# Expert weights and the initial gathered rows sent in twelve transfers behind the scores of two attention sites, in an eight-core stack of four decoder blocks

## What was changed

The two transfers of four experts each become eight of one expert each (512 KB). The first two still go out at once behind layer 1's last `ffn_down`; each further one waits for one more stream's scores, of site 4 for pieces 2 to 5 and of site 5 for pieces 6 and 7. The transfer that fills `xs` becomes four of a quarter each, behind the scores of the four streams of site 5. The counts that TensorE and GpSimd wait for follow. SyncE issues all twelve in this order; nothing that an engine computes is changed.

```diff
@@ TensorE @@
                     if kind == "weights":
-                        pe.wait_ge(part_in[step[1]], 4 * 16 if step[1] == 1 else 16)
+                        pe.wait_ge(part_in[step[1]], 16 if step[1] in (0, 2, 3) else 4 * 16)
@@ GpSimd @@
                         if s == 0:
-                            pool.wait_ge(zeros_in, 16)
+                            pool.wait_ge(zeros_in, NS * 16)
@@ SyncE @@
                 ring.wait_filled(sp, ("ffn_down", 1, NU - 1))
-                for k in (4, 5):
-                    lo, hi = W_PARTS[k], W_PARTS[k + 1] if k + 1 < len(W_PARTS) else W_N
+                rest = no_rows.shape[0] // NS
+                for piece in range(NE):
+                    if piece > 1:
+                        sp.wait_ge(scores_done, NU * 4 + 2 * (piece - 1))
+                    lo = W_AT[f"up_e{piece}"][0]
+                    hi = W_AT[f"up_e{piece + 1}"][0] if piece + 1 < NE else W_N
                     to = W_PARTS[1] + lo - W_KEPT
-                    sp.dma_start(w_sb[:, to:to + hi - lo], weights[:, lo:hi]).then_inc(part_in[k], 16)
-
-                sp.dma_start(xs[:, :], no_rows[:, :]).then_inc(zeros_in, 16)
+                    sp.dma_start(w_sb[:, to:to + hi - lo], weights[:, lo:hi]).then_inc(part_in[4 + piece // 4], 16)
+                for piece in range(NS):
+                    sp.wait_ge(scores_done, NU * 5 + 2 * (piece + 1))
+                    sp.dma_start(xs[piece * rest:(piece + 1) * rest, :], no_rows[piece * rest:(piece + 1) * rest, :])\
+                        .then_inc(zeros_in, 16)
```

## The computation

```python
def block(x, ctx, layer):                        # layers 0, 1, 2; norms before or after by layer
    x = norm(x + mha(x, x, causal=True))
    x = norm(x + mha(x, ctx, causal=False))
    return norm(x + act(x @ up) @ down)
...
def _fuse_moe(x, ln_g, ln_b, rw, rb, fc1_w, fc1_b, fc2_w, fc2_b):      # layer 3
    h = _ln(x, ln_g, ln_b)
    logits = h @ rw.T + rb
    vals, idx = jax.lax.top_k(logits, K)         # K = 2 of E = 8
    gates = jax.nn.softmax(vals, axis=-1)
    N = x.shape[0] * x.shape[1]
    hf = h.reshape(N, D)
    h1 = jax.nn.gelu(jnp.einsum('nd,efd->enf', hf, fc1_w) + fc1_b[:, None, :], approximate=False)
    eo = jnp.einsum('enf,edf->end', h1, fc2_w) + fc2_b[:, None, :]
    gathered = eo[idx_f, jnp.arange(N)[:, None], :]
    return x + (gathered * gates_f[..., None]).sum(axis=1).reshape(x.shape)
```

## Baseline

| | before |
|---|---|
| time, median of 3 runs | 595.82 us (594.76 to 597.15) |
| the profiled execution: time, span | 593.41 us, 591.6 us |
| spans of the 8 cores | 591.6, 591.4, 580.4, 577.2, 588.3, 587.9, 589.5, 589.9 us |
| mean granted clock of the 8 cores | 0.967, 0.967, 0.997, 1.000, 0.991, 0.988, 0.987, 0.988 |
| TensorE matmuls busy | 547.7 us, 93% of the span |
| VectorE, ScalarE, GpSimd busy | 435.7, 337.8, 246.9 us |
| DMA | 22.32 MB, mean 38 GB/s |

### Its profile

The page is one execution under the profiler, slowest core; times in us unless marked ns, Lnnn a source line. Parts: engine busy times, 40 slices in busy tenths (PEclk is TensorE's granted clock), DMA queues, the critical chain, the costliest instruction groups (busy, mean ns, idle before and its releaser), DMA issues. The chain is left out here.

```text
span 591.6 us, 18816 instructions; the slowest of 8 cores (577.2 to 591.6 us)
## 1 busy us (share of the span) xinstructions
PE 547.7 (93%) x7449; PEld 423.5 (72%) x7456; DVE 435.7 (74%) x1081; ACT 337.8 (57%) x703; POOL 246.9 (42%) x354
## 2 busy tenths in 40 slices
PE   4899789999999999999998799999989988999997
PEld 3566557677788778769786566788667776867676
DVE  3998988888877786868748778976788998145543
ACT  2487775653454436435344456778888855455542
POOL 0145663541012120232779855758544536313330
PEclk9999999999999999999999989999999999888887
DMA  7343102000020000000004800000000000302103
GB/s 211 100 108 143 38 3 90 3 2 2 2 61 5 1 3 2 3 2 2 1 2 161 214 2 3 2 2 3 3 2 3 3 3 28 61 20 54 43 28 90
DMA packets 11285, 22.32 MB, mean 38 GB/s; under 512 B 2472, under 2 KB 9008, under 8 KB 10272
## 3 DMA queue, kind: packets, MB, share of 16 engines
q1 hardware_dynamic: 10208, 19.05, 11.5%
q0 software_dynamic: 992, 2.06, 1.1%
HBM read 18.52 MB, written 3.88 MB: 38 GB/s over the span
## 5 line engine op out<-in xcount | busy, mean ns | idle before, releaser
L1697 POOL TENSOR_SCALAR rstd<-stat 128x2 f32<-128x2 f32 x52 | 11.9, 229 | 215.5 <-DVE stat L1274 214.8
L1144 ACT ACTIVATE pT<-work 128x512 f32<-128x512 f32 x128 | 69.0, 596 | 53.5 <-PE work L864 52.7
L1409 DVE TENSOR_REDUCE top<-sc 128x16 f32<-128x1024 f32 x64 | 76.3, 1216 | 8.5 <-PE sc L842 5.4
L1422 DVE TENSOR_TENSOR probs<-sc,top 128x1024 f32<-128x1024 f32 x64 | 77.4, 1214 | 1.0 <-PE work L864 0.6
L1135 ACT ACTIVATE probs<-probs 128x1024 f32<-128x1024 f32 x64 | 66.9, 1055 | 12.9 <-DVE probs L1422 12.6
L864 PE MATMUL work<-const,probs 128*128 128x128 f32 x512 | 67.9, 276 | 4.3 <-ACT probs L1135 4.2
L1721 POOL TENSOR_SCALAR rows_out<-raw,stat,rstd 128x128 f32<-128x128 f32 x88 | 70.5, 811 | 2.4
L864 PEld LDWEIGHTS work<-const,probs 128*128 128x128 f32 x512 | 56.2, 141 | 11.7 <-ACT probs L1135 6.6
L757 PE MATMUL work<-hT,w_sb 128*128 128x256 f32 x192 | 48.2, 383 | 0.0
L1325 DVE TENSOR_SCALAR keys<-work,col 128x256 f32<-128x256 f32 x64 | 30.7, 482 | 22.9 <-PE work L757 22.8
L931 PE MATMUL work<-w_sb,attT 128*128 128x128 f32 x320 | 46.0, 283 | 0.8 <-DVE att L1455 0.4
(11 more groups left out here) (192 smaller groups left out, 1178.2 us busy)
## 6 DMA issues: line engine op xcount, KB each, us to landing
w_sb<-weights SPq DMA_DIRECT2D x3, 2048.0 KB, 8.4
w_sb<-weights SPq DMA_DIRECT2D x2, 1024.0 KB, 9.1
row<-rows SPq DMA_DIRECT2D x1, 1344.0 KB, 8.4
w_sb<-weights SPq DMA_DIRECT2D x1, 1280.0 KB, 5.5
xs<-no_rows SPq DMA_DIRECT2D x1, 1263.5 KB, 22.5
c_tok<-xs SPq DMA_DIRECT2D x19, 66.5 KB, 1.9
probs<-ys SPq DMA_DIRECT2D x3, 256.0 KB, 3.7
w_sb<-weights SPq DMA_DIRECT2D x1, 516.0 KB, 4.2
```

The costliest lines, as they stand in the source:

```text
L1144: nc.scalar.activation(pT[:, u % 2, 4 * half:4 * half + 4, :], bank, ACT.Copy)\
L1409: nc.vector.tensor_reduce(top[:, u % 2, :].rearrange("p (g j) -> p g j", g=RG), shift_operands(u)[0], X_AXIS, ALU.max).then_inc(max_done, 1)
L1422: nc.vector.tensor_tensor(probs4, S4, top4, ALU.subtract).then_inc(scores_read, 1)
```

## Measured

The kernel needs nearly the same time, 0.39% less.

| | before | after |
|---|---|---|
| median of 35 runs each | 594.76 us | 592.28 us |
| lowest | 590.96 us | 589.60 us |
| profiled execution: time, span | 593.41 us, 591.6 us | 592.45 us, 590.6 us |

The ratio is 0.9961, with a 95% interval of 0.9946 to 0.9976: about 2.3 us less (0.0039 x 594.76), clear of the noise. The ratio itself lies within half a per cent of 1; the far end of its interval, 0.54%, lies just outside.

What follows compares the result with a forecast made beforehand. TensorE was taken as the bound, busy 93% at site 4's start. Removing 3.2 us of stop and 1.6 us of lower clock saves about 4.8 us on core 0, nearer 2.5 us overall: 593.3 us, range 588.5 to 598.5.

Steps and rivals of the forecast that it cites:

- The cause: Start of site 4: TensorE stops 3.24 us inside a matmul group, its instructions arriving late because their queue shares the DMA engines.
- The sum on core 0: Site 4, core 0: removing the 3.2 us stop and 1.6 us of lower clock saves together about 4.8 us.
- The share that reaches the end: End of the kernel, slowest core: of core 0's gain, between 1.7 and 4.8 us remains, nearer to 2.5 us.
- What has to be spread out: Start of site 4: leaving 1 MB there and sending the rest in pieces of 512 KB or less removes the stop.
- Pieces at their new places: Later places: a piece landing in 3.4 us should not starve instructions; waits for data stay met, no new TensorE wait.
- The way to a slower kernel: Last stage: clock 0.82 instead of 0.84 costs 2.7 us; with one or two new 1.5 us stops, 599 us; slower 0.14.

## Afterwards

### Why the prediction was right, and where it read too much into the burst

The forecast was 593.3 us, some 2.5 us less than before and about as likely within half a per cent (0.44) as faster by more (0.42). Measured were 592.28 us against 594.76 us, ratio 0.9961 (0.9946 to 0.9976), or 2.3 us less.

- **The cause.** The prediction took TensorE's stop of 3.24 us at site 4 for instructions that arrive late behind the burst of the three transfers (two of 2,048 KB of weights, one of 1,263.5 KB of rows). That is the main cause of the measured gain. On core 0 the 16 KB block of instructions that TensorE ran out of began 21.4 us after the first issue of the burst, and 14.2 us after it with the change; before the change TensorE went on 1.4 us behind its landing. On the eight cores the stop is the longer the later this block landed: 4.34 us at 23.5 us, 0.78 us at 19.8 us, none at 19.0 us. With 4.2 MB more in the burst, all of it written to DRAM, core 0 stopped for 9.5 us in all, and the kernel took 605.23 us in one run where the kernel before took 594.4 us.
- **The sum on core 0.** Forecast: 3.2 us of stop and 1.6 us of lower clock, 4.8 us. Measured from the first issue of the burst to a fixed group of site 5: 53.1 us before, 48.4 us after, 4.7 us less, of which the stop is 3.2 us and the lower clock 1.4 us.
- **The share that reaches the end.** Forecast: between 1.7 and 4.8 us, nearer to 2.5 us, since core 7 had no stop and still ended only 1.7 us before core 0. The mean of the eight cores in that stretch fell from 50.7 to 48.4 us, by 2.3 us, and the kernel's time by as much. That the forecast came so close is in part luck. The 1.7 us are the difference of two other losses, and no run ties either to the burst: core 0 had a clock of 0.84 in its last stage in that one execution (core 2, whose stop at site 4 was the longest, had 0.99), while cores 4 to 7 had a stop of 3 to 8 us near 500 us in both kernels. After the change the slowest core was always one of cores 4 to 7, and in the traced execution before it these lost only 0.5 us on average in the stretch. How much they lost there in other executions on that chip isn't known. On the second chip the die with the late stop was 2.5 us shorter with the rows alone held (587.6 against 590.1 us), so there the gain does reach the slowest cores.
- **What has to be spread out.** Here the prediction went too far: it laid the gain to leaving 1 MB at the place and sending the rest in pieces of 512 KB or less. 1.6 MB went out at once even so, and 2.1 MB within 6 us. With both weight transfers at once as before and only the rows' 1.3 MB held back, the stretch was 48.4 us on every core and the kernel took 590.71 and 591.26 us beside 594.4 us: the whole gain. With all twelve pieces sent at once the stops were back (1.05 to 2.42 us on six cores) and the stretch took 50.0 us. Neither the cutting up of the transfers nor the waits in front of the weights gave anything there that this one wait doesn't.
- **Pieces at their new places.** The prediction had them harmless and the later waits met. No core shows a stop by issue from 318 to 392 us, and the stretch is the same 48.4 us on all eight cores though six more pieces travel in it. But the margin is not the 100 us and more that it gave for the weights: TensorE's waits for them stand in site 5. On core 0 the last packet of weights ended at 364.2 us, and the next scores behind these waits began at 371.6 us, so 7 us is the most that was left.
- **The way to a slower kernel.** It was that TensorE without its pause is granted less in the last stage. The slowest core after the change had a clock of 0.95 from 480 to 592 us, core 0 before 0.84; nothing of it is seen.

What stays open is what in the burst holds the block up. Two things are excluded as its condition. Long packets are not needed: with the twelve pieces at once they were at most 20,216 bytes where the kernel before has 40,432, and with the burst enlarged they were 16,384 bytes until after the first stop, which came all the same. The rows are not needed either, since in that run they started only after it. Two explanations are left. One is that the burst simply has to be over in time: it ended 18.7 to 23.3 us after its first issue before the change, 13.0 to 16.4 us with the rows held, and a block had to land by about 19 us. The other is that traffic from DRAM to DRAM, as the rows and the added copy are, holds a block up more than traffic from DRAM to SBUF: with the rows first the first block began 11.2 to 12.7 us after the first issue, with 4.2 MB of weights alone 7.1 to 10.2 us. No run varies the two apart.

The Trainium skill, DMA: Bandwidth & Descriptors, section "Queues, rings and completion order", has each DMA engine take turns between its queues, a whole packet at a time, where a packet is a bundle of typically 9 to 17 descriptors. No run here shows how the packets in the trace, of which one took 0.76 us for 16,384 bytes of weights and 3.0 us for 40,432 bytes of rows in the median, make up such a bundle. The cause of the late stop on one die wasn't looked for either.

### What to carry to other kernels

A transfer that nobody waits for can still stop an engine, if its burst stands between the engine and its next instructions. Look for idle time released by issue in the middle of a group of like instructions, under a stretch of full DMA, and compare it with the landings on the queue that brings instructions. A wait in front of one transfer may then do what twelve pieces do: here the 1.3 MB at the end of the burst were enough. Where the metric is the slowest of many cores, measure the mended stretch on each core between two fixed instructions: here that gave 48.4 us on eight cores, while the totals of those cores lay 15 us apart.

### What was not expected of the hardware

- TensorE runs only a few us ahead of its instruction transfers. Counted from the first issue of the burst, the block landed at 15.0 to 15.5 us undisturbed, and TensorE ran dry at 20.4 to 20.5 us. It goes on 1.3 to 1.5 us behind a landing, so the block must land by about 19 us: some 3.5 to 4 us of slack. Landings at 18.9 and 19.0 us cost nothing, one at 19.8 us cost 0.78 us.
- A burst of 4.2 MB of weights that lasted 12 to 15 us cost nothing, one of 5.5 MB in 18 to 22 us up to 5.6 us on a core (core 2, 53.95 - 48.4), and one of 9.7 MB in 42 to 46 us 8.4 to 14.0 us (56.8 and 62.4 less 48.4).
- Late instructions aren't always named "issue": with the rows sent first, four cores stood for 0.5 to 1.1 us in front of the same group and the profile named VectorE, whose instruction ran no later than in a kernel where TensorE didn't stop.
- The cores of one die are 10 to 13 us longer than those of the other by the medians of the dies (588.8 and 575.9 us after the change, 587.7 and 577.3 us with the rows alone held), and a stop of 3 to 8 us near 500 us is a good part of it on the first chip. It was cores 4 to 7 there, and cores 0 to 3 on the second chip.
